# All matmuls but the transposes take their weight columns in four tiles of 32

## The edit

The helper through which all matmuls but the transposes go now cuts the weight columns into pieces of 32, each with an instruction of its own that reads the same moving data and writes its own 32 partitions of the bank. A product with 17 or 32 weight columns stays one instruction, one of 64 becomes two and one of 128 four. A semaphore is signalled by the last piece alone.

```diff
+TILE = 32
...
         @block.tensor
         def _(pe):
             def mm(o, lhsT, rhs, start=True, stop=True):
-                return nc.tensor.matmul(o, lhsT, rhs, start=start, stop=stop, skip_group_check=True)
+
+                m = lhsT.shape[-1]
+                for c in range(0, m, TILE):
+                    part = slice(c, min(c + TILE, m))
+                    last = nc.tensor.matmul(o[part, :], lhsT[:, part], rhs, start=start, stop=stop, skip_group_check=True)
+                return last
```

## The program it belongs to

```python
def _L0_conv_ref(x, Wc, bc, Wkk, bkk, Wck, bck, b_ad, Wf, bf):
    f = jax.nn.relu(jnp.einsum('oc,nchw->nohw', Wc, x) + bc[None, :, None, None])
    gk1 = jax.nn.relu(jnp.mean(x, axis=(2, 3)) @ Wc.T + bc)
    g_kern = (gk1[:, :, None] * Wkk[None, None, :] + bkk[None, None, :]).reshape(N, Cm, k, k)
    xm = x.reshape(N, C, k, H // k, k, W // k).max(axis=(3, 5))
    sk = jax.nn.relu(jnp.einsum('oc,nckl->nokl', Wc, xm) + bc[None, :, None, None])
    gs = jnp.stack([g_kern, sk], axis=2)
    dynW = jax.nn.relu(jnp.einsum('oj,ncjkl->nockl', Wck, gs) + bck[None, :, None, None, None])
    ...
    y = jax.vmap(conv_one)(f, dynW) + b_ad[None, :, None, None]
    out = jnp.einsum('oc,nchw->nohw', Wf, y) + bf[None, :, None, None]
    return out

def _L1_conv_ref(x, w_qkv, b_qkv, w_proj, b_proj):
    WIN = 8
    HEADS = 8
    ...
    qkv = xf @ w_qkv.T + b_qkv
    ...
    attn = jnp.einsum('bhxyqd,bhxykd->bhxyqk', q * scale, k9)
    attn = jnp.where(vmask[None, None, :, :, None, :], attn, neg)
    attn = jax.nn.softmax(attn, axis=-1)
    out = jnp.einsum('bhxyqk,bhxykd->bhxyqd', attn, v9)
    ...
    out = out @ w_proj.T + b_proj
    return out.transpose(0, 3, 1, 2)
...
x = x + _L0_conv_ref(_gn(x), ...)
x = x + _L1_conv_ref(_gn(x), ...)
```

## Baseline

| what | value |
|---|---|
| time, median of 3 runs | 4972.29 us (4968.36 to 4988.23) |
| the profiled execution | 4979.36 us, span 4977.6 us |
| TensorE busy, matmuls | 4586.1 us (92%), 50182 |
| TensorE weight loads | 2420.5 us (49%), 50182 |
| VectorE busy | 3793.3 us (76%) |
| ScalarE busy | 3219.1 us (65%) |
| GpSimd busy | 1167.5 us (23%) |
| chain that ended last | PE 42%, SyncE's queue 27%, DVE 17% |

### Profiler output for the unedited kernel

How to read it: one execution, slowest core, us unless ns; L and a number is a source line. 1 busy time by engine, 2 the same in 40 slices (tenths; PEclk the granted TensorE clock), 3 DMA queues, 4 the chain that set the end, 5 groups by cost and what they waited for, 6 DMA issues and landing times.

```text
span 4977.6 us, 124660 instructions
## 1 busy us (share of the span) xinstructions
PE 4586.1 (92%) x50182; PEld 2420.5 (49%) x50182; DVE 3793.3 (76%) x8391; ACT 3219.1 (65%) x6689; POOL 1167.5 (23%) x1484
## 2 busy tenths in 40 slices
PE   5899999999999999999999999999999999999998
PEld 2354545444545544555444554545454455455443
DVE  3777877877877877877877778778778778778774
ACT  1466666666666666666667666666666676666675
POOL 1222222222222222222222222222222222222220
PEclk9999999999999999999999999999999999999999
DMA  2244343343342343343443433443433433434421
GB/s 45 49 84 74 61 81 57 68 85 70 64 81 52 73 85 62 70 69 62 79 83 62 71 63 62 84 76 62 78 56 68 85 68 66 67 60 79 84 51 36
DMA packets 185392, 340.39 MB, mean 68 GB/s; under 512 B 69376, under 2 KB 119168, under 8 KB 180720
## 3 DMA queue, kind: packets, MB, share of 16 engines
q1 hardware_dynamic: 184816, 332.42, 37.0%
HBM read 38.85 MB, written 37.75 MB: 15 GB/s over the span
## 4 chain that ended last, share of the span: by engine, by line
PE 42%; SPq 27%; DVE 17%; issue 4%; DMA 4%; ACT 3%; POOL 3%; ACTq 0%; POOLq 0%; DVEq 0%
SPq L506 14%; SPq L507 13%; PE misc L682 12%; PE mxp L682 11%; PE score L682 9%; DVE max_pair L1114 5%; PE acc_a L682 5%; PE acc_b L682 4%; DMA k_rows<-split_h 3%; DVE rest L1079 2%; DVE xn L1032 2%; DVE max_side L1114 2%; DVE max_set L1114 2%; POOL split_l L629 2%; ACT split_h L918 1%
## 5 line engine op out<-in xcount | busy, mean ns | idle before, releaser
L952 ACT ACTIVATE probs<-score 128x512 f32<-128x512 f32 (+2 forms) x5120 | 2550.6, 532 | 936.2 <-PE score L682 894.8
L1114 DVE TENSOR_REDUCE max_pair<-mxp 128x1 f32<-128x384 f32 (+1 forms) x3840 | 1975.8, 572 | 804.5 <-PE mxp L682 798.7
L682 PE MATMUL score<-q_rows,k_rows 104*128 104x256 bf16 (+3 forms) x9216 | 1715.7, 273 | 140.4 <-ACT probs L952 118.7
L682 PE MATMUL mxp<-k_rows,q_rows 96*128 96x384 bf16 (+3 forms) x10752 | 1440.4, 278 | 107.4 <-DMA k_rows<-split_h 86.8
L682 PEld LDWEIGHTS score<-q_rows,k_rows 104*128 104x128 bf16 x9216 | 713.2, 99 | 1164.2 <-ACT probs L952 578.3
L682 PE MATMUL acc_a<-probs,v_tok 128*17 128x256 f32 (+4 forms) x15360 | 986.6, 340 | 3.5 <-DVE turned L1135 1.5
L682 PEld LDWEIGHTS mxp<-k_rows,q_rows 96*128 96x128 bf16 (+1 forms) x10752 | 683.6, 105 | 501.3 <-DVE max_pair L1114 142.4
L682 PE MATMUL acc_b<-probs,v_tok 128*17 128x256 f32 (+2 forms) x8704 | 530.9, 316 | 0.3 <-ACT probs L952 0.3
L629 POOL TENSOR_TENSOR split_l<-rest,split_m 128x384 bf16<-128x384 f32 x384 | 353.4, 927 | 665.6 <-DVE split_m L1082 407.9
L682 PEld LDWEIGHTS acc_a<-probs,v_tok 128*17 128x17 f32 x15360 | 333.5, 96 | 336.9 <-issue 224.4
L918 ACT ACTIVATE split_h<-misc,qk_b 128x384 bf16<-128x384 f32 x384 | 223.0, 581 | 336.7 <-PE misc L682 166.8
(11 more groups left out here) (78 smaller groups left out, 3118.4 us busy)
## 6 DMA issues: line engine op xcount, KB each, us to landing
q_rows<-split_h SPq DMA_DIRECT2D x768, 72.0 KB, 2.6
k_rows<-split_h SPq DMA_DIRECT2D x768, 72.0 KB, 2.6
x_in<-in_x SPq DMA_DIRECT2D x32, 1152.0 KB, 6.6
k_rows<-split_m SPq DMA_DIRECT2D x512, 72.0 KB, 2.6
q_rows<-split_m SPq DMA_DIRECT2D x512, 72.0 KB, 2.6
out<-x_old SPq DMA_DIRECT2D x96, 384.0 KB, 2.3
v_tok<-v_tok SPq DMA_DIRECT2D x256, 102.0 KB, 5.0
k_rows<-split_l SPq DMA_DIRECT2D x256, 72.0 KB, 2.6
```

What stands on the lines that cost most here:

```text
L682: return nc.tensor.matmul(o, lhsT, rhs, start=start, stop=stop, skip_group_check=True)
L952: nc.scalar.activation(probs[s % 2][:, j, 0:w], score[n % 2][:, 0:w], ACT.Exp).then_inc(s_ex, 1)
L1114: nc.vector.tensor_reduce(dst, src, AX.X, ALU.max, negate=True).then_inc(s_mr, 1)
```

## Expected

TensorE's in-order stream, 92% busy, was taken as slowed by tiling switches, with VectorE and row transfers limiting the gain. Keeping 2.7 us of each half-image, 172 us, gave 4972 - 172 = 4800 us, range 4700 to 4950 us.

## Timing with the edit

Change in run time: +2.8%.

The changed kernel takes 5116.27 us (median; 5114.62 to 5128.09), beside 4977.55 us for the kernel before. The ratio is 1.0283, 95% interval 1.0255 to 1.0311: slower by 139 us, where 4800 us were forecast.

The account below looks back on a forecast made before the run.

Parts of the forecast that it names:

- The tiling switches: On TensorE, 75 to 85 changes of tiling per attention half-image, about 0.09 us each way: about 7 us, or 450 us in all.
- The net saving: On TensorE, 400 us from uniform tiling after giving back perhaps 50 us; a bit under half, 172 us, reaches the end.
- The quarters on TensorE: Pieces 32 wide stream together at nearly the old pace, giving back perhaps 50 us on products of 128 and 192 columns.
- a floor of 40 ns for each piece: Rival on TensorE: 256-column products take 160 instead of 110 ns, giving about 5150 us; chance of slower 0.12.
- The row transfers: In every second half-image SyncE's 48 issues of 0.59 us take 28 us regardless of TensorE; gain ahead turns into waiting.
- VectorE's full schedule: In stretches with maximum products VectorE is busy 89 of 96 us, so they shrink by a few per cent only.

## Looking back

### Why the prediction was wrong

**The tiling switches: right in kind, too large in size.** It was said that a change of tiling costs TensorE about 0.1 us each way and that the uniform tiling saves it. It does on the way that can be read off: two 256-column score products ahead of the products with the values (acc_a, 17 weight columns) hold TensorE for 0.23 us instead of 0.31 us. The Trainium skill says in "TensorEngine Tiling (Array Packing)", Key Properties, that a change of tiling mode drains the engine, and that different tiles work in parallel; the traces agree, with these 0.08 us and with four pieces of 256 columns in 0.115 us. The net saving was put at 400 us. With the transfers that SyncE issues for the q and k rows reduced from 48 to 24 for a half-image, so that TensorE hardly waits for them, the change took 273 us off TensorE's busy time (4486.3 to 4213.6 us) and 122 us off the kernel (4672.9 to 4551.2 us).

**The quarters on TensorE: right.** They were expected to stream together at nearly the old pace, and the way to a slower kernel was seen in a floor of 40 ns for each piece, which would make it 0.16 us for the four instead of 0.11 us and about 5150 us for the kernel. There is no such floor: four pieces of 256 columns pass in 0.115 us. The kernel got slower, but by another way than the one named, and that the 5150 us lie close to the measured 5116 us is chance.

**The row transfers: the step that failed.** It was said that SyncE needs 28 us for its 48 issues whatever TensorE does, and that TensorE's gain ahead of them can at worst turn into waiting. Neither held. From the first issue to the end of the last, a set of 48 took 32.4 us before, since 28 us leave out the pauses and the long issues, and 35.1 us after. Twice as many matmuls were priced on TensorE alone, and their effect on SyncE was put at nothing. But they are also 7.3 MB more program to fetch, in 844 packets instead of 397. An issue on SyncE beside which a packet of TensorE's program is fetched often takes more than 0.8 us instead of 0.59 us: 389 of 627 such issues did, with 1.38 us in their median. Issues over 0.8 us rose from 266 to 466, those beside a fetch from 187 to 389, and all issues together ran 349 us over instead of 179 us.

**This longer train of issues is the main cause of the measured 139 us.** It was shown without cutting a weight column. A kernel whose 128-wide products stay whole, but whose TensorE program is nearly doubled by cutting other products along their moving columns (12.3 MB instead of 6.5), loses 138 us, with 411 long issues. The same cut in a kernel with 24 row transfers, which doesn't wait for them, loses 25 us, though TensorE is 96% busy there. The change itself costs 139 us with 48 transfers and gains 122 us with 24. Scaled from 5.8 to 7.3 MB, the 113 us that the longer program loses by the transfers would be about 140 us, an estimate. The rest of the 260 us between the two outcomes would then be gain on TensorE that turned into waiting, which was not measured by itself.

The rows are not all that comes late. SyncE issues an output store behind the 48 row transfers, GpSimd waits for the store, VectorE for GpSimd, and TensorE for VectorE's maxima. These three waits rose from 252 to 344, from 59 to 143 and from 16 to 103 us with the change; with 24 transfers the first is 20 us and the last 2 us. The prediction had VectorE's full schedule (busy 89 of 96 us) as a bound on the gain, but not that VectorE itself is held up by SyncE's queue.

The Trainium skill, in "Runtime: NRT & Kernel Launch", Instruction fetch mechanics, says that an engine fetches its program in blocks of 16 KiB through a DMA queue of its own and that the cost of crossing a block is "mostly hidden". The packets of 16 KB agree. The second part fits with 24 transfers, where TensorE's busy time fell by 273 us with twice as many packets. With 48 it doesn't: the issues of SyncE beside a fetch ran 304 us over instead of 135 us, the kernel waited for them, and here the measurement decides.

**The clock: left out of the sum.** The waits cost more than their length. After a stop of 7.27 us TensorE came back at 1.2 GHz, half its full clock (granted clock 0.50), and sixteen products that pass in 0.87 us took 1.71 us; such stretches made up 234 us before and 574 us after. The kernel before shows the same on a smaller scale: it stopped for 3.62 us at 2540 us in the run and came back at half clock. The Trainium skill, in "TensorE: Matmul & The Clock Gate", Why this matters for your kernels, warns of idle gaps of TensorE between bursts; the trace agrees, with these two stops. TensorE was busy for 174 us more with 48 transfers than with 24 in the changed kernel (4387.6 and 4213.6 us), and for 100 us more in the kernel before (4586.1 and 4486.3 us). If that is the slower clock alone, it grew by 74 us with the change, an estimate.

**What stays open.** By which path a fetch for TensorE stretches an issue on SyncE was not found. With 440 more fetch packets for GpSimd, in a kernel that ran half as long again for other reasons, the long issues stayed at 269, so it isn't fetch of any kind at any rate. How the 139 us divide between later rows, the later output store and the slower clock behind the waits was not measured; no kernel kept the long issues and the full clock.

### What to carry to other kernels

The count of instructions is a cost outside its engine too: before matmuls are multiplied, look at the row of the instruction queue on the page, and at whether a train of DMA issues stands in the chain that ended last. If SyncE's queue is a quarter of that chain, as here, try to shorten it first: 24 transfers instead of 48 with the same bytes were worth 315 us, and only behind that did the uniform tiling pay, with 122 us. These are times of a kernel in which part of the rows are those of other heads, so they say what the issues cost, not how to do with half of them. Look also at what stands in the queue behind the train. And a wait of TensorE of 3.6 us or 7.3 us was followed by a stretch at half clock, which belongs into its price.

### What the runs showed of the hardware

- A DMA issue on SyncE takes 0.59 us as a rule. In the changed kernel those over 0.8 us beside which TensorE's program was fetched took 1.38 us in the median and up to 2.2 us; 83% of the long issues had such a fetch beside them, 7% of the short. The issues without a fetch beside them ran 15 us over in the kernel before and 17 us in the changed one, those with one 135 and 304 us.
- Halving the issues at the same bytes, each with 32 partitions instead of 16, left the time of an issue at 0.59 us; a transfer into q_rows landed after 2.9 us in the median instead of 2.5 us.
- On GpSimd most waits long met took 17 ns in the kernel before, and some 43 ns; in a row of them each takes 43 ns and the next starts after 87 ns.
- Pieces of 64 moving columns in fp32, four side by side, cost little: 24.1 thousand acc matmuls became 69.6 thousand, and TensorE's busy time rose from 4486.3 to 4510.5 us with 24 transfers.
